# Stacked parts in the second attention's scores, and the third attention's small chain on 128 partitions

## The diff under test

In the second attention the queries are laid out as 96 rows: high, low and high part of two heads' groups (32 rows) below one another, and the keys as high, high and low part, so that one matmul over 96 rows sums the three products. A unit becomes four matmuls of 256 columns. The first batch's stack is written by ScalarE and VectorE, those of the other batches and the keys by DMA from SBUF to SBUF; the zeros around the keys are written beforehand by ScalarE and GpSimd. The second half of the value weighing moves before the transposes, and a ScalarE copy of the output weights moves into the unit loop. In the third attention the chain's rows are spread by chunk over 128 partitions with 128 columns and 3 on either side; key products move from beside the taps to after the map, GpSimd's power goes ahead of a split, and one of the final scalings goes from ScalarE to VectorE.

```diff
-        kd = pair("kd", [P, BH, T])
+        kd = sb("kd", [P, QUADS, 2, T], F32R)
+        stack = [sb("stack0", [P, G, QUADS, P], F32R), core.stack_kept]
 # sync
+                sp.wait_ge(kd_zero, 2)
+                sp.wait_ge(kt_done, 2)
+                for s, part in enumerate(KEY_PARTS):          # (0, 0, 1)
+                    for j in range(QUADS):
+                        for m in range(2):
+                            head = slice(j * ROWS + m * HD, j * ROWS + (m + 1) * HD)
+                            sp.dma_start(as_f32(kd[s * ROWS + m * HD:s * ROWS + (m + 1) * HD, j, m, :]),
+                                         as_f32(kt[part][head, :])).then_inc(kd_done, 16)
+                def stack_queries(b):
+                    for s, part in enumerate(PARTS):          # (0, 1, 0)
+                        for j in range(QUADS):
+                            sp.dma_start(as_f32(stack[b % 2][s * ROWS:(s + 1) * ROWS, :, j, :]),
+                                         as_f32(q[part][j * ROWS:(j + 1) * ROWS, :, b * P:(b + 1) * P])
+                                         ).then_inc(stacked[b % 2], 16)
 # gpsimd
-                for half in range(2):
-                    pool.wait_ge(kt_done, half + 1)
-                    for s in range(2):
-                        pool.tensor_tensor(kd[s][:, :, half_of(half)], ..., select..., ALU.mult)
 # tensor: scores(u)
-                    for n, (ql, kl) in enumerate(((0, 0), (1, 0), (0, 1))):
-                        for r in range(ROW_TILES):
-                            rows = slice(r * ROWS, (r + 1) * ROWS)
-                            mm = pe.matmul(bank[2 * (u % 2) + r][:, :].rearrange("p (m k) -> p m k", m=BH),
-                                           q[ql][rows, g, tokens], kd[kl][rows, :, tokens], start=n == 0, stop=n == 2)
+                    for j in range(QUADS):
+                        mm = pe.matmul(bank[2 * (u % 2) + j // 2][:, j % 2 * 2 * P:(j % 2 + 1) * 2 * P]
+                                       .rearrange("p (m k) -> p m k", m=2), stack[b % 2][0:STACK, g, j, :],
+                                       kd[0:STACK, j, :, tokens], start=True, stop=True)
 # tensor: unit loop
                     if live and phase == 0:
                         weigh_values(b, 0)
+                        weigh_values(b, 1)
...
                     transpose_probs(u - 2)
...
-                    if live and phase == 0:
-                        weigh_values(b, 1)
 # scalar, and the like with four tensor_copy on vector for the low part
+                def stack_high(g):
+                    for s in (0, 2):
+                        for j in range(QUADS):
+                            act.activation(stack[0][s * ROWS:(s + 1) * ROWS, g, j, :],
+                                           as_f32(q[0][j * ROWS:(j + 1) * ROWS, g, 0:P]), ACT.Copy)
```

```diff
-        padded, acc = sb("padded", [KINDS * B, D + 2 * PAD]), sb("acc", [KINDS * B, D])
+        padded, acc = sb("padded", [P, P + 2 * PAD]), sb("acc", [P, P])
-        z, zstat, zmv = sb("z", [SETS * B, D]), ...
+        z, zstat, zmv = sb("z", [ROWS, P]), ...               # ROWS = 64
 # tensor
-                for c in range(DC):
-                    mm = pe.transpose(bank[0][0:KINDS * B, c * P:(c + 1) * P], stat[:, c, :, :]..., core.ident)
+                pe.transpose(bank[0][:, PAD:PAD + P], columns(1), core.ident[:, :])
+                product(pe, bank[0][:, 0:PAD], [columns(0)], [core.ident[:, P - PAD:P]], True, True)
+                mm = product(pe, bank[0][:, PAD + P:P + 2 * PAD], [columns(2)], [core.ident[:, 0:PAD]], True, True)
-                ahead.multiply(pe, 3)
+                ahead.multiply(pe, 1)
                 pe.wait_ge(z_done, 1)
...
-                ahead.multiply(pe, 2)
+                ahead.multiply(pe, 4)
 # gpsimd
                 ahead.low(pool, 7)
-                ahead.low(pool, 8)
                 pool.wait_ge(rs_in, 1)
                 pool.tensor_tensor(rs[:, :], rs[:, :], core.neg_half[...], ALU.pow).then_inc(rs_done, 1)
+                ahead.low(pool, 8)
 # vector
-                    mark(dve.scalar_tensor_tensor(acc[:, :], padded[:, t:t + D], taps[:, t:t + 1], acc[:, :], ...))
+                    tap = dve.scalar_tensor_tensor(acc[:, :], padded[:, t:t + P], taps[:, t:t + 1], acc[:, :], ...)
 # scalar: final scaling of the crucial features
-                for c in range(DC):
+                for c in range(DC - 1):
                     for b in range(B):
                         last = act.activation(fc[:, c, b * P:(b + 1) * P], ..., scale=amap[:, c, 0, b:b + 1])
                     last.then_inc(crucial_scaled, 1)
+                    ahead.drain(act, 1)
```

More of the change, by code:

```diff
@@ L86, in keep_kv @@
     def keep_kv(self, ctx):
-        self.sb(ctx, "l1_wkv_kept", [P, 2, DC * 2 * P])
+        self.stack_kept = self.sb(ctx, "l1x_stack1", [P, 4, 4, P], F32R)
     def statistics(self, dve, b):
@@ L1323, in l1_layer @@
     KV, G, HD = L1_GROUPS, L1_QUERIES, L1_DIM
-    ROWS, COLS = 64, 32
-    ROW_TILES, COL_TILES = P // ROWS, P // COLS
+    COLS, COL_TILES = 32, 4
+    QUADS, ROWS, PARTS, KEY_PARTS = 4, 32, (0, 1, 0), (0, 0, 1)
+    STACK = ROWS * len(PARTS)
+    LANDED = 16 * QUADS * len(PARTS)
     UNITS = B * G
@@ L1348, in l1_layer @@
         a, at = sb("a", [P, G, KV, HD]), pair("at", [P, G, P])
-        same, select = sb("same", [P, KV]), sb("select", [P, BH])
         top = [sb(f"top{n}", [P, KV]) for n in range(2)]
         xn, w_q, raw = sb("xn", [P, B, D]), pair("w_q", [P, DC, D]), sb("raw", [P, DC, D])
+        stack = [sb("stack0", [P, G, QUADS, P], F32R), core.stack_kept]
         ffn.norm.claim()
-        made, same_ready, select_ready = sem("made"), sem("same_ready"), sem("select_ready")
-        filled = sem("filled")
+        filled, kd_zero, stacked = sem("filled"), sem("kd_zero"), [sem("stacked0"), sem("stacked1")]
+        first_hi, first_lo = sem("first_hi"), sem("first_lo")
         kt_full, kt_hi, kt_done, kd_done = sem("kt_full"), sem("kt_hi"), sem("kt_done"), sem("kd_done")
@@ L1376, in _ @@
                 sp.dma_start(raw[:, :, :], dram["L1x_wq"]).then_inc(raw_loaded, 16)
+                sp.wait_ge(kd_zero, 2)
[5 more added lines that the diff above has]
+                            sp.dma_start(as_f32(kd[s * ROWS + m * HD:s * ROWS + (m + 1) * HD, j, m, :]),
+                                         as_f32(kt[part][head, :])
+                                         ).then_inc(kd_done, 16)
                 sp.wait_ge(w_ready, 1)
@@ L1379, in _ @@
                 sp.dma_start(raw[:, :, :], dram["L1x_wo"]).then_inc(raw_loaded, 16)
-                sp.wait_ge(q_full, 2 * G)
-                sp.wait_ge(w_ready, 2)
-                ffn.load(sp)
+                def stack_queries(b):
[4 more added lines that the diff above has]
+                                         ).then_inc(stacked[b % 2], 16)
+                sp.wait_ge(q_done, G)
+                sp.wait_ge(vt_full, 2)
+                stack_queries(1)
+                for b in range(2, B):
+                    if b == BH:
+                        sp.wait_ge(q_done, 2 * G)
+                        sp.wait_ge(w_ready, 2)
+                        ffn.load(sp)
+                    sp.wait_ge(s_full, G * (b - 1))
+                    stack_queries(b)
                 sp.wait_ge(s_full, UNITS)
@@ L1390, in _ @@
             def _(pool):
[L1391 to L1399, removed]
                 pool.wait_ge(core.var_done, n_power + 1)
@@ L1402, in _ @@
                                    ).then_inc(core.rstd_done, 1)
+                pool.wait_ge(core.xn_done, B * (n_norm + 1))
+                pool.memset(as_f32(kd[:, QUADS - 1, :, :]), 0.0).then_inc(kd_zero, 1)
                 def split_low(n, w):
@@ L1463, in scores @@
                     wait(pe, shifted, u - 1)
-                    for n, (ql, kl) in enumerate(((0, 0), (1, 0), (0, 1))):
-                        for r in range(ROW_TILES):
-                            rows = slice(r * ROWS, (r + 1) * ROWS)
-                            mm = pe.matmul(bank[2 * (u % 2) + r][:, :].rearrange("p (m k) -> p m k", m=BH),
-                                           q[ql][rows, g, tokens], kd[kl][rows, :, tokens], start=n == 0, stop=n == 2)
+                    if b == 0:
+                        pe.wait_ge(first_hi, 2 * QUADS * (g + 1))
+                        pe.wait_ge(first_lo, QUADS * (g + 1))
+                    elif g == 0:
+                        pe.wait_ge(stacked[b % 2], LANDED * ((b + 1) // 2))
+                    for j in range(QUADS):
+                        mm = pe.matmul(bank[2 * (u % 2) + j // 2][:, j % 2 * 2 * P:(j % 2 + 1) * 2 * P]
+                                       .rearrange("p (m k) -> p m k", m=2), stack[b % 2][0:STACK, g, j, :],
+                                       kd[0:STACK, j, :, tokens], start=True, stop=True)
                     mm.then_inc(s_full, 1)
@@ L1516, in _ @@
                 pe.wait_ge(core.xt_copied, B * n_norm + B)
```

(144 more changed lines are left out.)

6 lines of the change are left out of this document (removed).

## What the kernel has to compute

```python
# second: 32 query heads of 16 dimensions, 8 key heads
q = (x @ Wq).reshape(b, s, 8, 4, 16); k = (ctx @ Wk).reshape(b, s, 8, 16); v = ...
attn = softmax(einsum('bqhgd,bkhd->bhgqk', q, k) / 4)
out = einsum('bhgqk,bkhd->bqhgd', attn, v).reshape(b, s, 512) @ Wo
# third: the 76 largest channels of the map per position are "crucial"
crucial, others = mask * x, (1 - mask) * x
S1 = [max over channels, mean over channels] of crucial;  S2 = the same of others   # (8, 2, 512)
norm_active = lambda z: sigmoid(relu(batchnorm(z)))       # mean and variance over batch and length
return crucial * norm_active(conv1d(S1, w)) + others * norm_active(conv1d(S2, w))   # 7 taps, padding 3
```

## Baseline

| what | before |
|---|---|
| time, median of 3 runs | 1846.52 us (1846.12 to 1849.57) |
| the profiled execution: its time, and its span | 1851.29 us, 1849.3 us |
| TensorE busy in the span | 1786.6 us (97%) |
| VectorE, ScalarE, GpSimd busy | 1412.8, 651.4, 674.6 us |
| DMA traffic | 78.27 MB, 42 GB/s on average |
| granted TensorE clock, mean | 0.991 |

### Profiler output for the unedited kernel

How to read it: one execution, slowest core, us unless ns; L and a number is a source line. 1 busy time by engine, 2 the same in 40 slices (tenths; PEclk the granted TensorE clock), 3 DMA queues, 4 the chain that set the end, 5 groups by cost and what they waited for, 6 DMA issues and landing times. The chain is left out here.

```text
span 1849.3 us, 29570 instructions
## 1 busy us (share of the span) xinstructions
PE 1786.6 (97%) x10312; PEld 1503.7 (81%) x10312; DVE 1412.8 (76%) x2852; ACT 651.4 (35%) x1785; POOL 674.6 (36%) x453
## 2 busy tenths in 40 slices
PE   7999999999999999998999998889999999999998
PEld 6888889889888889986876654675888888888886
DVE  6777777777777777776548866889788888888886
ACT  4432232123332123124026655540343433343333
POOL 6643343444443343334050003434442433243321
PEclk9999999999999999999999997989999999999999
DMA  4111101011111111111010002010111110111011
GB/s 174 62 52 51 51 22 50 33 48 51 51 51 51 51 36 37 34 41 60 1 46 20 1 26 69 23 64 1 46 35 35 34 42 26 34 34 39 29 35 46
DMA packets 32026, 78.27 MB, mean 42 GB/s; under 512 B 4096, under 2 KB 10944, under 8 KB 31584
## 3 DMA queue, kind: packets, MB, share of 16 engines
q1 hardware_dynamic: 31968, 77.50, 12.9%
HBM read 75.39 MB, written 2.10 MB: 42 GB/s over the span
## 5 line engine op out<-in xcount | busy, mean ns | idle before, releaser
L658 POOL TENSOR_TENSOR l0x_comb<-l0x_neg,l0x_bias 128x1024 f32<-128x1024 bf16 x32 | 70.3, 2196 | 370.8 <-DVE l0x_probs L1061 358.4
L953 ACT ACTIVATE l0x_probs_t<-bank 128x512 f32<-128x512 f32 x32 | 19.1, 598 | 494.0 <-PE bank L795 494.0
L2918 POOL TENSOR_TENSOR l3x_q<-l3x_q,l3x_cross 128x512 f32<-128x512 f32 x64 | 89.9, 1410 | 187.9 <-DVE l3x_q L1889 187.9
L39 PE MATMUL bank<-l0x_w_v_hi,ctx_lo 128*128 128x256 f32 x512 | 144.9, 283 | 0.0
L37 PE MATMUL bank<-l0x_w_v_hi,ctx_hi 128*128 128x256 f32 x512 | 144.9, 283 | 0.0
L38 PE MATMUL bank<-l0x_w_v_lo,ctx_hi 128*128 128x256 f32 x512 | 144.9, 283 | 0.0
L937 ACT ACTIVATE l0x_probs<-l0x_probs,l0x_top 128x129 f32<-128x129 f32 x256 | 99.4, 390 | 49.5 <-DVE l0x_top L1067 49.5
L3105 ACT ACTIVATE l3x_probs<-l3x_probs,l3x_top 128x128 f32<-128x128 f32 x256 | 99.1, 388 | 38.2 <-DVE l3x_top L3186 38.1
L37 PE MATMUL bank<-ctx_hi,l0x_w_k_hi 128*128 128x512 f32 x256 | 103.7, 405 | 8.5 <-DVE ctx_lo L1145 8.5
L1107 DVE TENSOR_TENSOR x<-x,bank 128x512 f32<-128x512 f32 x120 | 82.1, 684 | 37.5 <-PE bank L39 37.5
L37 PE MATMUL bank<-l3x_qin_hi,l3x_w_q_hi 128*128 128x512 f32 x256 | 105.1, 411 | 2.2 <-ACT l3x_v L3139 1.9
(11 more groups left out here) (487 smaller groups left out, 5331.1 us busy)
## 6 DMA issues: line engine op xcount, KB each, us to landing
l0x_raw_k<-L_k_dram SPq DMA_DIRECT2D x32, 256.0 KB, 3.3
l0x_raw_v<-L_v_dram SPq DMA_DIRECT2D x16, 512.0 KB, 3.3
l0x_raw_q<-L_q_dram SPq DMA_DIRECT2D x16, 512.0 KB, 4.3
l0x_raw_o<-L_o_dram SPq DMA_DIRECT2D x16, 512.0 KB, 3.4
l3x_raw<-L_q_dram SPq DMA_DIRECT2D x16, 512.0 KB, 3.3
l3x_raw<-L_o_dram SPq DMA_DIRECT2D x16, 512.0 KB, 3.3
kv_raw<-L_kv_dram SPq DMA_DIRECT2D x8, 512.0 KB, 3.2
l0x_ctx_raw<-ctx_t_dram SPq DMA_DIRECT2D x4, 512.0 KB, 6.6
```

The lines of the kernel that those rows point to most:

```text
L39: return pe.matmul(out, lhs[1], rhs[0], start=False, stop=stop)
L658: pool.tensor_tensor(comb[:, :, :], neg[:, :, :], bias[:, j:j + 1, :].to_broadcast([P, B, P]), ALU.add).then_inc(comb_ready, 1)
L953: act.activation(probs_t[:, 0:BH, :], bank[6][:, :].rearrange("p (b n) -> p b n", b=BH), ACT.Copy).then_inc(t_act, 1)
L2918: pool.tensor_tensor(dst[:, part], dst[:, part], cross[n][:, :], ALU.add).then_inc(rotated, 1)
```

## Timing with the edit

Run time went down by 0.72%.

| what | after | before, same runs |
|---|---|---|
| time, median of 6 runs | 1834.1 us (1831.06 to 1834.9) | 1846.37 us (1844.25 to 1849.57) |
| ratio after to before, 95% interval | 0.9928 (0.9917 to 0.9940) | |
| the profiled execution: its time, and its span | 1834.82 us, 1833.1 us | 1851.29 us, 1849.3 us |

The kernel is faster by 12.3 us by the medians.

The account below looks back on a forecast made before the run. In the second attention TensorE and its hand-overs with VectorE set the pace; in the third, a serial chain. Savings of 6, zero and 8 us make 14 off 1846.5, less 1 for friction: 1833 us, range 1827 to 1841.

Parts of the forecast that it names:

- The second attention: Second attention's loop: shorter scores and a shorter wait before the reciprocal, limited by VectorE's own work, counted as 6 us.
- the wait: Second attention: VectorE's 1.57 us idle before a batch's reciprocal should shrink with both value products ahead of the transposes.
- VectorE's floor: Second attention's loop: VectorE's own work becomes the limit; with 14.2 us idle of 95, not all of both gains can land.
- the shorter scores in all units: Second attention: 1024 columns streamed instead of 1536, 0.2 to 0.25 us less per unit, 6 to 8 us over 32.
- The start: First batch: GpSimd's masked keys go, small copies and DMA issues come; ScalarE has room, so zero.
- The rival by which the stacking copies come late each batch: Each batch's first score waits about 3 us, the start 4 more; ends near 1860; slower given 0.06.
- The third attention: Serial chain from short scaling to map copy, 18.4 us, spread to 128 columns: 8 us saved.
- six taps: Third attention's chain: six taps taking 6.76 us, put at 0.35 each with 128 columns, save 4.7 us.
- nine other 512-wide steps: Third attention's chain: the nine other 512-wide steps, put at 0.27 us each with 128 columns, save 2.5 us.
- shorter products and transposes: Third attention's chain: shorter products and transposes save 1 us.
- Friction: Whole kernel: 1 us taken back from the 14 us of summed savings.

## Review

### Why the prediction was right, point by point

The kernel went from 1846.4 to 1834.1 us where 1833 was forecast, and both halves came out near their terms. The main causes: VectorE no longer waits for the second attention's values once per batch, and the third attention's serial chain takes 11.6 us instead of 18.2. Each half alone was timed: the second attention's part 0.9963 of before (0.9949 to 0.9977), about 6.8 us, the third's 0.9966 (0.9955 to 0.9978), about 6.3 us.

**The second attention: 6 us forecast, 6.8 measured; the size was right, the place was not.** The forecast took 0.2 to 0.25 us off each of 32 units because 1024 columns stream in place of 1536, and capped the sum by VectorE's work. A unit's scores did get 0.25 us shorter (0.97 to 0.72), but in three of four steps between units that bought nothing: they take 2.46, 3.06 and 4.00 us with and without it, because there VectorE's own two passes over 1024 columns (1.21 and 1.23 us) and its other work set the pace. All the gain of the steady loop falls in the one step of a batch in which VectorE waited 1.57 us for TensorE to turn the values back: 5.11 us before, 3.77 after. Ahead of that turning back lie, in order, two units' scores, the sixteen value products (the second eight behind eight transposes), ScalarE's copy of the weighed values, and beside this copy a third unit's scores. Shorter scores alone bring the step to 4.50 us: the products and the copy come sooner, but the copy still has to be waited for. Earlier value products alone bring it to 4.64: the copy is done in time, but TensorE's queue is still long. Both bring it to 3.77, near VectorE's work in it (1.21, 1.23, 0.36 and 0.69, together 3.49 us). So the two together are worth more than their sum. The forecast named both the wait and VectorE's floor; the step that failed is counting the shorter scores in all units.

**The start: zero forecast; it cost about 1.5 us, and luck hid that in the profiled execution.** The forecast held that ScalarE has room for the copies that stack the first batch. It hadn't. A query's high part (0.60 us) and eight such copies (2.63 us) follow one another on ScalarE, and VectorE's low parts, which wait for the high parts, come every 3.3 us instead of every 2.7. The first two rows are the kernel before, the others the changed kernel:

```profile
962.66 0.69 DVE L1681 SCALAR_TENSOR_TENSOR ctx_lo<-bank,ctx_hi 128x512 fp32r<-128x512 f32 x1 [2.03 <-ACT ctx_hi L1604]
965.38 0.69 DVE L1681 SCALAR_TENSOR_TENSOR ctx_lo<-bank,ctx_hi 128x512 fp32r<-128x512 f32 x1 [2.03 <-ACT ctx_hi L1604]
...
961.59 0.69 DVE L1705 SCALAR_TENSOR_TENSOR ctx_lo<-bank,ctx_hi 128x512 fp32r<-128x512 f32 x1 [1.60 <-ACT ctx_hi L1620]
964.87 0.69 DVE L1705 SCALAR_TENSOR_TENSOR ctx_lo<-bank,ctx_hi 128x512 fp32r<-128x512 f32 x1 [1.59 <-ACT ctx_hi L1620]
...
964.87 2.63 ACT L1627 ACTIVATE l1x_stack<-ctx_hi 32x128 fp32r<-32x128 f32 x8
```

From the first low part to the first maximum it takes 11.6 us in every trace with stacked scores, against 10.1 before (9.2 and 10.0 in the other two traces with the scores of before), although the 1.24 us that VectorE had waited there for GpSimd's masked keys are gone. In the two traces of the changed kernel with one part put back (the third attention as before, or the weighing behind the transposes) it is therefore about 1.5 us longer from the stage's first statistics on VectorE to the first maximum: 31.4 us against 29.8. In the changed kernel's profiled execution it is 29.7, because the first low part came 18.1 us after those statistics instead of 19.8: the granted clock in front of the scores was 1.00, where it was 0.94 in the traces of the kernel before (first row; the second is the changed kernel) and of those two:

```profile
937.00:964.00 27.00, 26.53 (x126) 22.21 (x127) 12.79 (x30) 9.68 (x16) 19.79 (x11) 0.94 0.22 79
...
936.00:964.00 28.00, 25.99 (x130) 21.65 (x131) 15.40 (x42) 22.20 (x41) 9.81 (x4) 1.00 0.48 100
```

(Columns: stretch, length, busy time of TensorE, its weight loads, VectorE, ScalarE and GpSimd with the instructions; clock; DMA share; GB/s.) That the higher clock comes from the change isn't shown. The 24 key copies, which leave the DMA queue one by one in 15.1 us (from 946.75 to 961.9 us), didn't set the start: the first scores begin at 963.72 us, while VectorE is busy with its own low parts and stacking copies until 966.56 and takes the first maximum at 966.59. The rival by which the stacking copies come late each batch (1860 us) didn't occur: the scores of later batches wait for VectorE's subtraction in the steady loop, as before. The 1.5 us go most of the way to explain why a loop that is 8.7 us shorter from the first to the last maximum (115.96 to 107.30, with the second attention's part alone) saves only some 6.8 us.

**The third attention: 8 us forecast, 6.3 measured.** The chain went from 18.2 to 11.6 us. The forecast had 4.7 us for six taps, 2.5 for nine other 512-wide steps and 1 for shorter products and transposes; measured are 4.5, 0.4 and 1.7. A tap was sized well: 0.352 us for 128 columns, against 0.740 for 512. But the 6.76 us of the six contained one tap of 2.89 us, stretched while GpSimd split key weights in the same 2.4 us, which the forecast took for the taps' own cost; without it the taps would have saved 2.3. The change moves that split behind GpSimd's power, and there it holds VectorE's first scaling, one of the nine, for 2.38 us instead of 0.34. So the hold only changed its place, and the term of the nine steps is the one that failed: without the hold it would be 2.5, as forecast. With the split moved once more the scaling took 0.34, and the chain was still 11.5 us, because TensorE was in a key product until then, at half clock for the most part: the 2 us are held from two sides at once. What follows the map was no longer than before: from the copy of the map to the first sum into x 12.0 us against 12.3 in the two traces, so the key products moved there did land in idle time.

**Friction: 1 us forecast; at least one piece of it is seen.** In the changed kernel's trace TensorE stood idle 3.28 us before the scores of unit 6, waiting for VectorE's low parts of the queries, and then ran at half speed:

```profile
987.59 1.22 PE L1481 MATMUL bank<-l1x_kd,l1x_stack 96*128 96x256 f32 x4 [3.28 <-DVE ctx_lo L1705]
988.74 3.64 PE L1500 MATMUL bank<-l1x_probs_t,l1x_v 128*32 128x512 f32 x16
```

The same scores take 0.74 us and the sixteen value products 1.92 us at full clock (in the trace of the second attention's part alone). The step behind it takes 6.47 us, against 4.27 in that run and 4.94 before: of the 8.7 us that the loop gains there, 6.5 are left in this execution (115.96 to 109.44 us from the first to the last maximum). So this execution lost 2.2 us to the lower clock here and was spared 1.6 us of it at the start.

### What to carry to other kernels

Where two engines hand work to each other, look at the steps of the loop one by one: a shorter product pays only in a step that waits for it, and two edits that lie ahead of the same wait should be judged together, since either alone can leave the other's wait standing. An engine that "has room" has it only until the added work makes its next result late: look at who waits for that engine there. A serial chain of small vector operations on few partitions is worth spreading over all of them: a quarter of the columns was half the time per operation here. Before background work is moved out of one operation's way, see which operation it will lie beside next.

### What the runs showed of the hardware

Three VectorE operations on fp32 in SBUF, each started while GpSimd was in a subtraction over SBUF, ended only 0.1 to 1.1 us after that subtraction, whatever their own size: a tap of 0.74 us took 2.89, a scaling of 0.34 took 2.38, a multiplication of 1.21 took 3.42, each beside one split of 2.4 to 3.4 us. Not every operation is held: the maxima of the third attention (reductions over 128x1024) took 1.20 us each whether GpSimd subtracted beside them or not. The Trainium skill, "SBUF — State Buffer", section "Who interferes with whom", says that the two engines share a pair of ports and that the one that comes second is blocked for the whole instruction; these rows agree.

A tap keeps a fixed part: 0.740 us for 512 columns (on 32 partitions) and 0.352 for 128 (on 128) is 1.01 ns a column and 0.22 us besides. The Trainium skill, "VectorE: DVE Perf Modes", section "The TRN2 errata — SBUF-src ops pay a fixed extra latency per instruction", describes a fixed cost per instruction; the rows agree that there is one.

TensorE's granted clock wasn't the same in the traces with stacked scores. From 964 to 1012 us it was 1.00 in the three kernels with the scores of before. In each of the four traces with stacked scores a part of that ran at the lower level of 1.2 GHz: the mean was 0.93 from 964 to 987 us in two (the third attention as before, and the weighing behind the transposes), and from 987 to 1012 us 0.87 in the changed kernel and 0.88 with the split moved, there after TensorE had stood idle 3.3 us. These last two are also the ones in which the clock in the 27 us before was 1.00 and not 0.94. It cost time only where TensorE set the pace: in the first two the steps between units there are the same as before. What makes the clock fall in one execution earlier than in another was not settled.
